# Reordering attention scores, FC blocks and low-half subtractions in a fused transformer block

**Profiler page.** One profiled execution on the slowest core, in us unless ns is written; L12 is line 12 of the kernel. 1 busy time (PEld: TensorE's weight loads), 2 busy tenths in 40 slices (PEclk: granted clock), 3 DMA queues, 4 the chain that ended last, 5 costly groups with the idle time before them and its releaser, 6 DMA issues.

```text
span 1496.2 us, 33691 instructions
## 1 busy us (share of the span) xinstructions
PE 1350.4 (90%) x11704; PEld 1278.7 (85%) x11704; DVE 960.1 (64%) x1773; ACT 763.1 (51%) x1445; POOL 426.4 (28%) x646
## 2 busy tenths in 40 slices
PE   5577999999999999999999999999999999999897
PEld 5467888898888898888898888889888888988887
DVE  4545666766667766666776666677666667666562
ACT  4244445655544664544565544566554456555443
POOL 1213233322233322223332223332222333222220
PEclk8576999999999999999999999999999999999999
DMA  8534555543455543455553345554345555434510
GB/s 210 72 59 60 75 86 71 77 67 61 63 82 70 84 68 61 62 76 79 75 75 62 59 70 84 70 81 72 63 61 73 84 70 77 66 61 61 73 22 15
DMA packets 120146, 106.95 MB, mean 71 GB/s; under 512 B 14000, under 2 KB 107056, under 8 KB 120112
## 3 DMA queue, kind: packets, MB, share of 16 engines
q1 hardware_dynamic: 120112, 106.50, 48.3%
HBM read 22.56 MB, written 8.39 MB: 21 GB/s over the span
## 4 chain that ended last, share of the span: by engine, by line
PE 63%; DMA 18%; SPq 6%; DVE 5%; issue 4%; ACT 3%; DVEq 0%; ACTq 0%
PE rows L362 20%; DMA KD<-k_lo 14%; PE wide_b L335 12%; PE wide_a L335 12%; PE score L384 9%; PE summed L397 5%; PE turn L342 4%; SPq L309 3%; DMA QD<-q_lo 3%; DVE q_lo L833 2%; ACT hidden_f L615 1%; ACT AT_hi L621 1%; SPq L291 1%; DMA X<-in_x 1%; SPq L304 1%
## 5 line engine op out<-in xcount | busy, mean ns | idle before, releaser
L725 DVE TENSOR_TENSOR A<-score,mask 128x512 f32<-128x512 f32 x256 | 167.7, 686 | 249.5 <-PE score L384 249.5
L384 PE MATMUL score<-QD,KD 48*128 48x128 f32 x1024 | 144.4, 412 | 104.9 <-DMA KD<-k_lo 81.7
L384 PEld LDWEIGHTS score<-QD,KD 48*128 48x128 f32 x1024 | 122.6, 305 | 131.2 <-issue 128.6
L735 DVE TENSOR_TENSOR hidden_l<-hidden_f,hidden_h 128x512 fp32r<-128x512 f32 x256 | 185.8, 745 | 50.7 <-ACT hidden_h L556 50.0
L362 PE MATMUL rows<-w_h,hidden_h 128*128 128x256 f32 x512 | 173.9, 340 | 1.0 <-DVE hidden_l L735 1.0
L556 ACT ACTIVATE hidden_h<-hidden_f 128x512 fp32r<-128x512 f32 x256 | 161.5, 631 | 7.2
L551 ACT ACTIVATE z2t_h<-turn 128x512 fp32r<-128x512 f32 x32 | 19.1, 597 | 280.6 <-PE turn L342 280.6
L362 PE MATMUL rows<-w_h,hidden_l 128*128 128x256 f32 x512 | 162.1, 317 | 0.0
L362 PE MATMUL rows<-w_l,hidden_h 128*128 128x256 f32 x512 | 161.6, 316 | 0.0
L362 PE MATMUL rows<-wproj_h,hidden_h 128*128 128x256 f32 x512 | 145.0, 283 | 0.0
L362 PE MATMUL rows<-wproj_l,hidden_h 128*128 128x256 f32 x512 | 144.9, 283 | 0.0
(11 more groups left out here) (128 smaller groups left out, 4172.7 us busy)
## 6 DMA issues: line engine op xcount, KB each, us to landing
QD<-q_hi SPq DMA_DIRECT2D x128, 128.0 KB, 4.9
KD<-k_hi SPq DMA_DIRECT2D x128, 128.0 KB, 6.7
X<-in_x SPq DMA_DIRECT2D x32, 256.0 KB, 2.6
VD<-VN SPq DMA_DIRECT2D x64, 128.0 KB, 3.7
QD<-q_lo SPq DMA_DIRECT2D x64, 128.0 KB, 7.3
KD<-k_lo SPq DMA_DIRECT2D x64, 128.0 KB, 7.9
XC<-in_x SPq DMA_DIRECT2D x64, 128.0 KB
DD<-ND SPq DMA_DIRECT2D x128, 64.0 KB, 2.4
```

What stands on the lines that cost most here:

```text
L384: mm = pe.matmul(score[g][:, P * c:P * c + P], KD[64 * g:64 * g + 3 * D, ch:H * P:NCH], QD[64 * g:64 * g + 3 * D, ch:H * P:NCH], start=Tru ...
L725: dve.tensor_tensor(A[:, n % 4, :].rearrange("p (c r) -> p c r", c=4), score[n % 2][:, :].rearrange("p (c r) -> p c r", c=4), mask4, ALU.m ...
L735: dve.tensor_tensor(HB[1][:, 2 * n:2 * n + 2, :].rearrange("p k t -> p (k t)"), HF[:, n % 2, :], HB[0][:, 2 * n:2 * n + 2, :].rearrange("p ...
```

**Starting point.**

| What | Value |
|---|---|
| time, median of 3 runs | 1493.48 us (1491.93 to 1496.65) |
| the profiled execution: span in the trace | 1496.2 us |
| TensorE (PE) busy | 1350.4 us, 90% |
| VectorE (DVE) busy | 960.1 us, 64% |
| ScalarE (ACT) busy | 763.1 us, 51% |
| GpSimd (POOL) busy | 426.4 us, 28% |
| mean granted TensorE clock | 0.926 |
| chain that ended last | PE 63%, DMA 18% (KD<-k_lo 14%), DMA issue queue 6%, DVE 5% |
| one mask, A<-score on DVE | 686 ns, 256 of them |
| KD<-k_lo, from issue to landing | 7.9 us |

**Reference program.**

```python
xn = layer_norm(x, ln1_w, ln1_b)
q, k, v = ...                            # (B, N, H, D) -> (B, H, N, D), H = D = 16
q = jax.nn.elu(q) + 1.0
k = jax.nn.elu(k) + 1.0
kv = jnp.einsum('bhnd,bhne->bnde', k, v)   # sums over heads, per token
qkv = jnp.einsum('bhnd,bnde->bhne', q, kv)
k_sum = k.sum(axis=1)
qk = jnp.einsum('bhnd,bnd->bhn', q, k_sum)
attn = qkv / qk[..., None]
x = x + attn @ o_w.T + o_b
h = gelu(layer_norm(x, ln2_w, ln2_b) @ fc_w.T + fc_b)
x = x + (h @ proj_w.T + proj_b)
...
x = x + attention_block(layernorm(x))
x = x + relu(layernorm(x) @ W1 + b1) @ W2 + b2
```

**Patch.** On TensorE the first scores move from between the halves of W2 to behind both halves and behind the turn of X; the turn of X2 moves from the middle of W2's second half to between the halves. Behind each of the first three FC blocks comes one attention step, and the last step comes behind the v block. VectorE's order of masks follows, ScalarE copies the second sums out behind v, and VectorE subtracts the low halves of q and k right behind the second ELU, ahead of the second reciprocal.

```diff
--- before.py
+++ after.py
@@ -425,25 +425,22 @@
                         def in_front(g, k):
                             if g == 0 and k % 2 == 0:
                                 after(pe, (g_lo, e, k // 2 + 1, 4))
-                            elif g == 1 and k == FB // 2 and live(m):
-                                turn_z2()
                         mm = token_rows(lambda part, k, g: HB[part][:, k, P * g:P * g + P], W2, FB, in_front, [g])
                         if g == TA - 1:
                             mm.then_inc(w2_ready, 1)
-                    if g == 0 and live(b):
-                        scores(0)
-                if live(m) and not live(e):
-                    turn_z2()
-                attend(0)
+                    if g == 0 and live(m):
+                        turn_z2()
 
                 if live(q):
                     extra = [(vc_ready, q - 1, 1, 1)] if peeled else []
                     after(pe, (z_ready, q, 1, 1), (z2l, m, 1, 1), *extra)
                     turn_rows(X).then_inc(z_turned, 1)
+                if live(b):
+                    scores(0)
                 if peeled and i == 1:
                     shift_sums(0)
 
-                for n, pair in enumerate((1, None, 2, 3)):
+                for n in range(4):
                     if live(m):
                         if n == 0:
                             extra = [(qk_act, q - 1, 2, 2), (gelu_made, m - 1, 4, 4)] if peeled else []
@@ -453,16 +450,26 @@
                         if peeled:
                             pe.wait_ge(w_lo, WFC_SPLIT)
                         blocks_of(WFC, Z2T, 2 * n, wide[n % 2]).then_inc(fc_ready, 1)
-                    if pair:
-                        attend(pair)
-
-                if live(f):
+                    if n < 3:
+                        attend(n)
+
+                def turn_z3():
+
                     extra = [(z2l, m, 1, 1), (z3l, f - 1, 1, 1)] if peeled else []
                     after(pe, (z3_ready, f, 1, 1), (zl, q, 1, 1), *extra)
                     turn_rows(Z3).then_inc(z3_turned, 1)
 
+                if not live(q):
+                    attend(3)
+                    if live(f):
+                        turn_z3()
+
                 if live(q):
                     for n, t in enumerate((2, 0, 1)):
+                        if n == 1:
+                            attend(3)
+                            if live(f):
+                                turn_z3()
                         if n == 0:
                             extra = [(qk_act, q - 1, 2, 2)] if peeled else []
                             after(pe, (zl, q, 1, 1), (gelu_made, m, 3, 4), *extra)
@@ -578,8 +585,8 @@
                         ins.then_inc(gelu_made, 1)
                         extra = [(proj_ready, m - 1, 1, 1)] if peeled else []
                         hidden_hi(m, n, gelu_made, [(w2_ready, f - 1, 1, 1), *extra], h_hi)
-                    if live(b) and n in (2, 3):
-                        sums(n - 2)
+                    if live(b) and n == 2:
+                        sums(0)
                 if peeled and i == 1:
                     act.wait_ge(w_bias, 1)
                 if live(q):
@@ -589,6 +596,8 @@
                                              wide[0][:, TT * k:TT * k + TT].rearrange("p (g t) -> p g t", g=TA), ACT.Identity,
                                              bias=qkv_bias[:, 4 + k:5 + k])
                     ins.then_inc(v_act, 1)
+                if live(b):
+                    sums(1)
                 if live(f):
                     hi_part(Z3T[0], z3_turned, f, [(w1_ready, f - 1, 4, 4)], z3h)
                 if live(q):
@@ -764,20 +773,20 @@
                 if live(m):
                     after(dve, (scale["x2"], m, 2, 2), (res_ready, m, 1, 1))
                     normalise(X2, X2, "x2", rs["x2"], z2_ready)
-                work(("mask", 0), ("mask", 1))
                 if live(m):
                     lo_part(Z2T[1], Z2T[0], z2h, m, [(fc_ready, m - 1, 4, 4)], z2l)
                 if live(e):
                     after(dve, (w2_ready, e, 1, 1), (x3b_ready, e, 1, 1), (stored, e - 1, 32, 32))
                     dve.tensor_tensor(OUTB[:].rearrange("p a c -> p (a c)"), rows[:, :], X3B[:].rearrange("p a c -> p (a c)"),
                                       ALU.add).then_inc(out_ready, 1)
-                work(("mask", 2), ("mask", 3), ("mask", 4))
+                work(("mask", 0), ("mask", 1))
                 if live(q):
                     lo_part(ZT[1], ZT[0], zh, q, [(vqk_ready, q - 1, 3, 3)], zl)
                 if live(f):
                     after(dve, (scale["x3"], f, 2, 2), (z3_turned, f - 1, 1, 1))
                     normalise(Z3, X3, "x3", rs["x3"], z3_ready)
-                work(("mask", 5), ("hidden", 0), ("mask", 6), ("mask", 7), ("hidden", 1), ("hidden", 2), ("hidden", 3))
+                work(("mask", 2), ("mask", 3), ("hidden", 0), ("mask", 4), ("mask", 5), ("hidden", 1), ("mask", 6), ("mask", 7),
+                     ("hidden", 2), ("hidden", 3))
                 if peeled and i == 1:
                     bias(0)
                 if peeled:
@@ -808,6 +817,11 @@
                     invert(0)
                 if live(q):
                     elu(1)
+                    for t, moved in enumerate((q_moved, k_moved)):
+                        after(dve, (qk_hi, q, t + 1, 2), (moved, q - 1, 96, 96))
+                        dve.tensor_tensor(QKL[t][:, :, :].rearrange("p g n -> p (g n)"), EXPRELU[:, t, :],
+                                          QKH[t][:, :, :].rearrange("p g n -> p (g n)").bitcast(F32),
+                                          ALU.subtract).then_inc(qk_lo, 1)
                 if live(b):
                     invert(1)
                     for g in range(TA):
@@ -827,12 +841,6 @@
                     after(dve, (at_hi, b, 1, 1), (o_ready, b - 1, 1, 1))
                     dve.tensor_tensor(ATL[:].rearrange("p g m t -> p (g m t)"), AT[:].rearrange("p g m t -> p (g m t)"),
                                       ATH[:].rearrange("p g m t -> p (g m t)").bitcast(F32), ALU.subtract).then_inc(at_lo, 1)
-                if live(q):
-                    for t, moved in enumerate((q_moved, k_moved)):
-                        after(dve, (qk_hi, q, t + 1, 2), (moved, q - 1, 96, 96))
-                        dve.tensor_tensor(QKL[t][:, :, :].rearrange("p g n -> p (g n)"), EXPRELU[:, t, :],
-                                          QKH[t][:, :, :].rearrange("p g n -> p (g n)").bitcast(F32),
-                                          ALU.subtract).then_inc(qk_lo, 1)
                 if live(f):
                     hidden_lo(f, 0, g_hi, g_lo)
                     hidden_lo(f, 1, g_hi, g_lo)
```

**Estimate beforehand.** TensorE was taken to set the end of a period of about 44.7 us. About 4.8 us saved less about 2.0 us given back: 2.8 us a tile, over some 30 tiles 84 us, so 1408 us, range 1365 to 1460.

**After the run.** Faster: a run takes 6.3% less time than it did.

The changed kernel takes 1400.36 us (median of 4 runs, 1398.95 to 1401.18) against 1492.76 us of the kernel before on the same chip (median of 4 runs), 92.4 us less. The ratio on record is 0.9367 with a 95% interval of 0.9341 to 0.9392; the two medians alone give 0.938. The profiled execution has a span of 1398.8 us.

The account below looks back on a forecast made before the run.

Parts of the forecast that it names:

- The wait and the slow passes: TensorE's wait for KD before the first scores, 2.86 us, plus slow passes behind it: about 4.8 us a tile.
- What is given back at the output projection: At the output projection, AT_lo up to 2 x 1.22 us later, 0.4 us slack: TensorE would stand about 2.0 us.
- The FC block between attention steps: On TensorE, one FC block (about 1.44 us) just covers the two masks of a step (1.37 us): nothing counted.
- The way to the slower side: Late denominators delay AT_lo over 4 us; the output projection's wait brings slow passes: 1505 us; slower had 0.07.

**Why the prediction was right, and where its terms were off.**

**The main cause.** The gain comes from taking away a wait of TensorE for the last q and k transfers, 2.86 us a tile before, together with the low clock that this wait brought. Behind the wait the granted clock averaged 0.56 over 6.9 us in one tile and 0.76 over 7.0 us in the next; now it is 1.00 through the whole period, and the wait is 0 in steady tiles. A period fell from 43.91 to 41.00 us on average, which over 31 periods is 90 of the 92.4 us measured. The forecast of 1408 us, with 2.8 us a tile, came close to 1400.36 us and 2.9 us a tile. The mechanism was right; that the number came so close is in part luck, because errors in its terms cancel. (1493.48 less 84 us is 1409.5 us and not 1408, which changes nothing.)

**The wait and the slow passes (4.8 us a tile forecast).** The second half of W2 does fill the wait. That the slow passes would go with it was only expected, and an experiment showed it: with 22 useless products added in the wait of the old kernel, and nothing moved, the clock stayed at 1.00 and the time fell from 1497.2 to 1442.5 us, about 1.8 us a tile. Without the filler a period of that run is 39.5 us, so the wait and the low clock cost 43.91 - 39.5 = 4.4 us. The term was a little too large because it was read off a tile with a long stretch of low clock: 12 passes behind the wait took 2.86 us there and 2.05 us in the next tile.

**What is given back at the output projection (2.0 us forecast).** The direction was right, the size was not: TensorE stands 0.45 us there and loses 0.6 us, since the projection starts 2.05 us behind the start of the 12 passes ahead of it and not 1.44 us. The prediction made AT_lo, the low half of the attention result, up to 2.4 us later, by two subtractions of 1.22 us. It came 1.03 us later, and moving the low halves alone makes only 0.56 us of that. One reason is their length: 1.22 us was their duration at the old place, beside additions on GpSimd; at the new place, where GpSimd is idle, they take 0.68 and 0.69 us. The other is that VectorE stood 0.66 us ahead of AT_lo in the old order, waiting for its high half from ScalarE, and the subtractions now fill that time. Moving an instruction changed its length, and the price should have been taken from VectorE's operations of the same size without GpSimd beside them, such as the masks at 0.69 us. The Trainium skill, "GPSIMD Engine Reference", section "1. Specifications", says that GpSimd shares its SBUF interfaces with VectorE and contends with VectorE's operations that have two SBUF inputs; both subtractions are such, and the 1.22 and 0.68 us agree. Not every subtraction beside GpSimd is lengthened: another of this shape took 0.69 us there.

**What was not counted.** The turn of X2 moved ahead of W2's second half, and TensorE now waits 0.46 us for X2 to be normalised; from the start of W2's first half to that turn are 3.59 us, where the half took 2.98 us undisturbed, so 0.6 us is lost. In all 41.00 - 39.5 = 1.5 us a tile is given back: 0.6 us at the output projection, 0.6 us here, and 0.3 us in small changes of the passes around moved pieces (from X's turn to the scores behind it are 0.53 us, from X's turn to the FC block behind it in the old order 0.41 us). So 4.4 less 1.5 us is the 2.9 us measured, where the forecast had 4.8 less 2.0 us.

**The place of the low halves.** The prediction counted their move as a cost alone. It is a cost at the output projection, but it is worth some 43 us in all: the new order of scores with the low halves back at their old place took 1446.5 us, 0.965 of the kernel before in the same comparison, against 0.937 with them moved. There VectorE spends 1.23 + 1.22 us on them, beside GpSimd, ahead of normalising X2, and TensorE waits 2.0 us a tile for X2, with the lower clock behind it in some tiles. The low halves moved in the old kernel, with nothing else, took 1487.9 against 1497.2 us; the wait for KD was still 2.7 us, because their transfers stand behind those of the high halves in the issuing queue and are issued only 0.6 us earlier. So the move is not what ends the wait for KD; it is what keeps the new order from standing elsewhere.

**The FC block between attention steps (priced at nothing).** This held: TensorE's steps wait 4.3 us for masks in the whole run after the change, in three waits in the first tile and in none of the steady ones. Without a block ahead of the first step TensorE stands: with scores behind both halves of W2 but the attention steps in their old pattern the kernel took 1546.4 us. There TensorE stood 1.56 us for the masks of the first step, and behind it the clock averaged 0.51 over 9.7 us in one tile and 0.82 over 9.7 us in the tile before. Not all of that loss is the missing block: the second sums came late as well, since ScalarE still copied them behind v, and that made the wait at the output projection 1.1 us longer.

**The way to the slower side** was a late AT_lo from late denominators. VectorE does wait for the denominators more than before, 18.2 us in the whole run against 6.2 us, but the difference is 12.0 / 32 = 0.4 us a tile. That is about the part of AT_lo's delay that the low halves don't explain (1.03 - 0.56 = 0.47 us), so this way was real but a tenth of the 4 us feared, and the output projection's wait stays at 0.45 us, with the clock at 1.00 behind it.

**What to carry to other kernels.**

A wait of TensorE costs more than its length when the granted clock falls behind it, so price the passes after the wait as well as the wait, and test it by filling the wait with useless products. Fill such a wait with work that is ready, and check that whoever consumes the late work also has something in front of it: the same move was worth 92 us with an FC block there and lost 49 us in a run without one, though part of that loss had another cause. When an instruction moves on VectorE, take its price from the new place, with GpSimd as it is there, and look whether its engine stood idle behind it: that time is free.

**What the runs showed of the hardware that was not expected.**

The clock fell behind shorter waits than the one the prediction was about. With the attention steps in their old pattern, a wait of 1.56 us was followed by 9.7 us at 0.51 in one tile and by 9.7 us at 0.82 in the tile before, and a wait of 1.59 us at the output projection by 1.00. Behind the wait of about 2.9 us in the kernel before, the clock averaged 0.56 over 6.9 us in one tile and 0.76 over 7.0 us in the next. With the low halves at their old place, two waits of 2.02 us in successive tiles were followed by a clock of 1.00 and one of 0.75 in the next 6.9 us. Two waits of 0.45 and 0.46 us in a period left it at 1.00. So the length of one wait alone does not settle how long the clock stays low, or whether it falls; what else does was not measured.

A subtraction of 128 x 512 on VectorE with both inputs in SBUF took 1.22 us beside additions on GpSimd and 0.68 us without. In the trace before, none of the 224 without one of GpSimd's additions of 128 x 256 or 128 x 512 beside it took more than 0.69 us, and the 128 beside one took 0.68 to 1.53 us, so an addition beside it can lengthen it and need not.
